# Two attentions with a set-up block: last rows and keys through Wq ahead of the keys, constants from ScalarE

## The chip, the cores and the metric

The kernel runs on one Trainium2 chip on all 8 of its cores, the same program on each; a core computes 4 of the 32 batches and no data passes between cores. A core has TensorE (PE), VectorE (DVE), ScalarE (ACT), GpSimd (POOL) and SyncE (SP), which run their own instruction lists in order and meet at semaphores, and 16 DMA engines. TensorE has a clock of two levels, 1.2 and 2.4 GHz; the granted clock in the profile is 0.5 or 1.0 for them. The metric is the device time of the slowest core in microseconds (us).

## The reference, cut to what matters

For each batch x is [128, 320], the context c is [128, 192], of which the first 124 rows are `enc` and the last 4 are `ca`; 8 heads of 40.

```
query = x @ Wq;  keyt = enc @ Wk;  valt = enc @ Wv
hs = mha(query, keyt, valt)                              # attention A
ca_q1 = einsum('btc,th->bch', ca, Wq_ca)[:, indices]     # c and h, 128 of the 192 rows
ca_hs1 = mha(ca_q1, x, x)                                # attention B
ca_hs2 = mha(ca_hs1 @ Wq, ca @ Wk_ca, ca @ Wv_ca)        # attention C, 4 keys
out = (hs + ca_hs2) @ Wout + b_out + x
```

Attention C has four keys a head. So the kernel never forms `ca_hs1 @ Wq`: it makes once, for all batches of the core, g = Wq times the masked keys `ca @ Wk_ca` ("keys through Wq") and vw = the masked values `ca @ Wv_ca` times Wout. These two, with the products `ca @ Wk_ca` and `ca @ Wv_ca` ("last rows"), are the set-up work.

## The kernel before, in words

Everything is written out by hand: each engine's block is one list, and a call's place in the list is its place in time. Wide products run in split precision: a weight or an activation is rounded to float32r ("h", by ScalarE), the rest ("l") is the difference, taken by VectorE or GpSimd, and three matmuls replace one. Last rows (L548) and keys through Wq (L559) run on plain float32, with no rounding, and so need nothing but their loads and a mask.

The start, up to the scores B of batch 1, is the part that the change touches. In the order of TensorE:

- 8 warm-up matmuls of 512 columns on zeros (L711);
- `project_first_queries` (L490 to L504): x @ Wq of batch 0 in three chunks of Wq, each as soon as it is loaded, rounded and split; the last one needs `wq_split` 3 of VectorE;
- `project_keys(0, 0, ...)`, `transpose_queries(0)`, `project_keys(0, 1, ...)`: the keys of batches 0 and 1, 20 matmuls, which need the context, Wk, and the parts of both;
- in the loop, batch 0: `scores_B`, `last_rows(0)` (keys, into a_bank), `project_values`, `scores_A`, `transpose_maxima`, `last_rows(1)` (values, into r1), `shifted_scores_B`, `keys_behind_wq` (L552), `project_queries(1)`, transposes of the scores A, `project_keys(1, 0, ...)`, `apply_probs_B`, `transpose_queries(1)`, `values_through_wout`, `scores_C`; then batch 1 starts with `scores_B(1)`.

Batches 1 to 3 follow in a fixed pattern with little idle time on TensorE.

SP issues all loads, in the order of L338 to L363: x and Wq, then context, Wk, the constants (masks and signs), c_raw (the last four rows of the context, repeated, the queries of attention B), Wv, the operands of the last rows, x of batch 1, then WqT, Wout, the second context. On VectorE `stack_queries(n)` (L997) makes the stacked bfloat16 parts of the queries of attention B in four steps; n = 0 is batch 0, n = 1 the other three. `mask_last_rows` (L1029) puts the last rows into block form, k2blk and v2blk. `max_B`, `high_maxima`, `low_maxima` make row maxima of the scores B and their parts, which TensorE transposes (L582) and VectorE adds to the queries (`fill_queries`). ScalarE rounds weights and copies PSUM banks to SBUF; `place_g` (L912) copies keys through Wq out of b_bank, which `transpose_maxima` also uses. The four steps that make q_nat (high parts, residue, middle parts, low parts) go to and fro between ScalarE and VectorE ahead of each `transpose_queries`.

## Time and profile before

| | us |
|---|---|
| median of 3 runs | 74.34 (73.71 to 74.41) |
| profiled execution | 74.45 |
| span of its slowest core (core 1) | 72.6 |
| spans of its cores | 71.3 to 72.6 |
| TensorE busy | 64.2 (88%) |
| VectorE busy | 50.8 (70%) |
| ScalarE busy | 41.2 (57%) |
| GpSimd busy | 26.9 (37%) |

The span runs from the first to the last instruction of a core; 74.45 us of the execution stand against 72.6 us of the slowest span, so 1.85 us lie around it. Busy shares of TensorE count a matmul for as long as it is in the pipeline, at either clock. The traffic of the loads fills the first 22 us; from there on DMA is nearly idle.

### The profile page before, as it was taken

How to read it: one execution, taken by the hardware profiler on the slowest of the kernel's cores; microseconds unless marked ns; L12 is line 12 of the kernel's file. 1: busy time of each engine (PE TensorE's matmuls, PEld its weight loads, DVE VectorE, ACT ScalarE, POOL GpSimd, SP SyncE). 2: the span in 40 equal slices, each digit the busy share in tenths (PEclk: the TensorE clock that was granted, in tenths of full speed). 3: DMA queues.
4: the chain of work that ended last, by engine and by line, in shares of the span. 5: the costliest groups of instructions: out<-in, count | busy, mean ns of one | idle time of the engine just before them, and what ended most of it. 6: DMA issues, size and time to landing. Idle time of an engine off the chain costs nothing.

```text
span 72.6 us, 1731 instructions; the slowest of 8 cores (71.3 to 72.6 us)
## 1 busy us (share of the span) xinstructions
PE 64.2 (88%) x620; PEld 53.6 (74%) x620; DVE 50.8 (70%) x142; ACT 41.2 (57%) x97; POOL 26.9 (37%) x47
## 2 busy tenths in 40 slices
PE   4978636999999999899999999999999998996940
PEld 1325216998899998798977998978997996893720
DVE  3063249375769998409999833999957899799950
ACT  5252448535093858997359973439990477823100
POOL 5995000000647210288490476354066466000000
PEclk9999999999999999999999999999999999999996
DMA  0968999999982000005162002000003000000023
GB/s 5 234 143 260 286 240 241 259 288 295 384 320 78 5 0 0 0 0 179 29 170 86 0 0 99 0 0 0 0 0 98 6 0 0 0 9 0 0 74 107
DMA packets 4608, 7.07 MB, mean 97 GB/s; under 512 B 840, under 2 KB 3016, under 8 KB 4600
## 3 DMA queue, kind: packets, MB, share of 16 engines
q1 hardware_dynamic: 4600, 6.96, 33.4%
q8 instruction: 5, 0.08, 0.5%
q14 instruction: 3, 0.02, 0.2%
HBM read 5.98 MB, written 0.98 MB: 96 GB/s over the span
## 4 chain that ended last, share of the span: by engine, by line
PE 55%; DVE 21%; DMA 10%; issue 4%; SPq 3%; ACT 2%; DVEq 0%
DMA wk<-in_wk 10%; PE s_bank L636 6%; PE r L473 5%; PE t_bank L645 4%; PE r L537 4%; DVE maxA L1047 4%; PE a_bank L661 4%; PE b_bank L614 3%; PE r L474 3%; PE b_bank L606 3%; DVE shift L1080 3%; PE a_bank L548 2%; PE s_bank L575 2%; SPq L340 2%; PE r L476 2%
## 5 line engine op out<-in xcount | busy, mean ns | idle before, releaser
L445 POOL TENSOR_TENSOR p_lo<-pA,p_hi 124x512 f16<-124x512 f32 x6 | 7.0, 1165 | 11.6 <-ACT p_hi L856 10.6
L1047 DVE TENSOR_REDUCE maxB<-s_bank 128x4 f32<-128x512 f32 x8 | 5.3, 679 | 2.2 <-PE s_bank L575 2.1
L419 POOL TENSOR_TENSOR x_l<-xT,x_h 128x256 fp32r<-128x256 f32 x3 | 2.2, 732 | 11.8 <-ACT x_h L793 11.6
L1047 DVE TENSOR_REDUCE maxA<-s_bank 128x4 f32<-128x496 f32 x8 | 5.3, 664 | 1.0 <-PE s_bank L636 1.0
L636 PE MATMUL s_bank<-kT,qT 64*128 64x124 f32 x64 | 5.7, 284 | 0.0
L848 ACT ACTIVATE pB<-t_bank 128x512 f32<-128x512 f32 x8 | 4.3, 592 | 2.0 <-PE t_bank L593 2.0
L1080 DVE TENSOR_TENSOR shift<-s_bank,maxA 128x496 f32<-128x496 f32 x8 | 5.4, 670 | 0.0
L645 PE MATMUL t_bank<-ident,shift 128*124 128x128 f32 x32 | 4.9, 276 | 0.3 <-DVE shift L1080 0.3
L636 PEld LDWEIGHTS s_bank<-kT,qT 64*128 64x128 f32 x64 | 4.8, 187 | 0.3 <-issue 0.2
L1025 DVE SCALAR_TENSOR_TENSOR m_st<-r,const 128x512 bf16<-128x512 f32 x4 | 3.0, 751 | 2.9 <-PE r L537 2.8
L853 ACT ACTIVATE pA<-t_bank 124x512 f32<-124x512 f32 x8 | 4.7, 592 | 0.3 <-PE t_bank L645 0.3
L856 ACT ACTIVATE p_hi<-t_bank 124x512 f16<-124x512 f32 x8 | 4.8, 597 | 0.0
L432 POOL TENSOR_TENSOR v_lo<-v_res,v_mid 124x320 bf16<-124x320 f32 x4 | 3.1, 772 | 3.9 <-ACT v_mid L793 3.9
L711 PE MATMUL s_bank<-warm 128*128 128x512 bf16 x8 | 3.6, 631 | 1.0 <-DVE warm L974 1.0
L429 POOL TENSOR_TENSOR v_res<-v_nat,v_hi 124x320 f32<-124x320 f32 x4 | 3.1, 769 | 3.7 <-ACT v_nat L793 3.6
L661 PE MATMUL a_bank<-v_hi,p_hi 124*128 124x41 bf16 x32 | 4.4, 182 | 0.0
L606 PE MATMUL b_bank<-pB,x 128*64 128x128 f32 x64 | 4.4, 278 | 0.0
L661 PE MATMUL a_bank<-v_mid,p_lo 124*128 124x41 bf16 x32 | 4.4, 181 | 0.0
L661 PE MATMUL a_bank<-v_hi,p_lo 124*128 124x41 bf16 x32 | 4.4, 180 | 0.0
L661 PE MATMUL a_bank<-v_lo,p_hi 124*128 124x41 bf16 x32 | 4.4, 180 | 0.0
L661 PE MATMUL a_bank<-v_mid,p_hi 124*128 124x41 bf16 x32 | 4.4, 180 | 0.0
L645 PEld LDWEIGHTS t_bank<-ident,shift 128*124 128x124 f32 x32 | 3.6, 139 | 0.6 <-DVE shift L1080 0.5
(192 smaller groups left out, 214.7 us busy)
## 6 DMA issues: line engine op xcount, KB each, us to landing
x<-in_x SPq DMA_DIRECT2D x4, 256.0 KB, 9.6
xT<-in_xT SPq DMA_DIRECT2D x4, 192.0 KB, 8.3
out<-y SPq DMA_DIRECT2D x4, 160.0 KB, 1.9
wq<-in_wq SPq DMA_DIRECT2D x3, 176.0 KB, 4.3
cT<-in_cT SPq DMA_DIRECT2D x2, 256.0 KB, 7.8
wqT<-in_wqT SPq DMA_DIRECT2D x1, 512.0 KB, 7.2
wout<-in_wout SPq DMA_DIRECT2D x1, 480.0 KB, 9.4
vw<-vw_parts SPq DMA_DIRECT2D x3, 160.0 KB, 3.1
```

What stands on the lines that cost most here:

```text
L445: g.tensor_tensor(m.p_lo[0:SE, u, :, :], m.pA[0:SE, u, :, :], m.p_hi[0:SE, u, :, :], ALU.subtract).then_inc(s.p_split, 1)
L473: mm(dst, act_h(k), w_h[:, k, :], start=(k == 0), stop=False)
L606: last = mm(m.b_bank[slot_rows(u), ch * S:(ch + 1) * S], m.x[:, b, 2 * ch + u, :], m.pB[:, u, ch, :], start=True, stop=True)
L636: last = mm(m.s_bank[u][:, ch * SE:(ch + 1) * SE], m.qT[slot_rows(u), b % 2, ch, :], m.kT[slot_rows(u), b // 2, ch, at:at + SE], start=Tru ...
L645: last = nc.tensor.transpose(m.t_bank[u][0:SE, ch * S:(ch + 1) * S], m.shift[:, u, ch, :], m.ident[:, :])
L661: last = mm(m.a_bank[:, h * (D + 1):(h + 1) * (D + 1)], p[0:SE, u, ch, :], val[0:SE, b % 2, h, :], start=(n == 0), stop=(n == len(pairs) - 1))
L711: mm(m.s_bank[0][:, :], m.warm[:, :], m.warm[:, 0:1].to_broadcast([128, 512]), start=True, stop=True)
L848: nc.scalar.activation(m.pB[:, u, :, :], blocks(m.t_bank[u], S, PAIRS), ACT.Exp).then_inc(s.expB_made, 1)
L853: nc.scalar.activation(m.pA[0:SE, u, :, :], blocks(m.t_bank[u], SE, PAIRS), ACT.Exp).then_inc(s.expA_made, 1)
L856: nc.scalar.activation(m.p_hi[0:SE, u, :, :], blocks(m.t_bank[u], SE, PAIRS), ACT.Exp).then_inc(s.p_hi_made, 1)
L1047: v.tensor_reduce(dst, scores, AX.X, ALU.max).then_inc(sem, 1)
L1080: v.tensor_tensor(m.shift[:, u, :, :], scores_of_A(u), over(m.maxA[:, u, :], SE), ALU.subtract).then_inc(s.shifted, 1)
```

## The change

Last rows (both) and keys through Wq go ahead of the keys of batches 0 and 1 on TensorE. Their loads stand directly behind Wq. Constants, the last mask and c_raw are issued by ScalarE, ahead of its table load. Warm-up is 18 matmuls of 256 columns, with 3 and 4 more ahead of the second and third chunk of Wq. On VectorE `stack_queries(0)` goes ahead of the last low part of Wq; `stack_queries(1)` goes to GpSimd as six steps; the context is rounded on VectorE and split on GpSimd, as is Wv. `place_g` goes ahead of the copies of the keys on ScalarE, Wout's rounding behind the first exponentials. `transpose_maxima(0)` and `shifted_scores_B(0)` go ahead of the values and the scores A.

```diff
-WARM_UP = 8
+WARM_UP, WARM_COLS = 18, 256
+WARM_BEFORE_CHUNK = (3, 4)
...
 # SP
             for k in range(NX):
                 sp.dma_start(m.wq[:, k, :], wq[:, k, :]).then_inc(s.wq_loaded[k], 16)
+            sp.dma_start(m.caT[:], caT).then_inc(s.ca_loaded, 16)
+            sp.dma_start(m.wkca[:], wkca).then_inc(s.ca_loaded, 16)
+            sp.dma_start(m.wvca[:], wvca).then_inc(s.wvca_loaded, 16)
+            sp.dma_start(m.wqT[:, 0:NX - 1, :], wqT[:, 0:NX - 1, :]).then_inc(s.wqT_loaded, 16)
+            sp.dma_start(m.wqT[SLOT:128, NX - 1, :], wqT[0:SLOT, NX - 1, :]).then_inc(s.wqT_loaded, 16)
             sp.dma_start(m.cT[:, 0, :, :], cT[0]).then_inc(s.cT_loaded[0], 16)
             sp.dma_start(m.wk[:, :, :], wk).then_inc(s.wk_loaded, 16)
-            sp.dma_start(m.const[:, :], const).then_inc(s.const_loaded, 16)
-            sp.wait_ge(s.c_zeroed, 1)
...
             sp.dma_start(m.wv[:, :, :], wv).then_inc(s.wv_loaded, 16)
...
             sp.dma_start(m.xT[:, 1, :, :], xT[1]).then_inc(s.xT_loaded[1], 16)
+            sp.dma_start(m.cT[:, 1, :, :], cT[1]).then_inc(s.cT_loaded[1], 16)
             sp.dma_start(m.x[:, 0, :, :], x[0]).then_inc(s.x_loaded[0], 16)
...
 # GpSimd
+            def stack_later_queries():
+                span = slice(1, B)
+                pool.wait_ge(s.c_loaded, 32)
+                pool.wait_ge(s.const_loaded, 16)
+                g.tensor_copy(m.c_hi[:, span, :], m.c_raw[:, span, :]).then_inc(s.c_later, 1)
...
+            def split_value_weights():
+                for k, (rows, chunks) in enumerate(((slice(0, 128), slice(0, NC - 1)), (slice(0, SLOT), slice(NC - 1, NC)))):
+                    pool.wait_ge(s.wv_rounded, k + 1)
+                    g.tensor_tensor(m.wv_l[rows, chunks, :], m.wv[rows, chunks, :], m.wv_h[rows, chunks, :], ALU.subtract
+                                    ).then_inc(s.wv_split, 1)
+
...
+            stack_later_queries()
+            split_context(0)
+            split_value_weights()
             split_x(1)
             split_context(1)
             split_values(0)
...
 # TensorE
                 for k in range(NX):
+                    if k > 0:
+                        keep_warm(WARM_BEFORE_CHUNK[k - 1])
                     pe.wait_ge(s.wq_rounded, k + 1)
...
             def transpose_maxima(b):
                 pe.wait_ge(s.max_split, b + 1)
                 wait(pe, s.weighted, b)
+                if b == 0:
+                    pe.wait_ge(s.g_placed, 2)
...
+            keep_warm(WARM_UP)
             project_first_queries()
-            pe.wait_ge(s.wk_zeroed, 4)
-            pe.wait_ge(s.wk_split, 2)
-            project_keys(0, 0, m.t_bank[0])
-            pe.wait_ge(s.wk_split, 4)
+            last_rows(0, m.wkca, m.a_bank)
             pe.wait_ge(s.ident_made, 1)
             transpose_queries(0)
-            project_keys(0, 1, m.t_bank[1])
+            last_rows(1, m.wvca, m.r1)
...
                 scores_B(b)
                 if b == 0:
-                    last_rows(0, m.wkca, m.a_bank)
+                    keys_behind_wq()
+                    pe.wait_ge(s.wk_zeroed, 4)
+                    pe.wait_ge(s.wk_split, 2)
+                    project_keys(0, 0, m.t_bank[0])
+                    pe.wait_ge(s.wk_split, 4)
+                    project_keys(0, 1, m.t_bank[1])
+                    transpose_maxima(b)
                 project_values(b)
                 if b > 0:
                     apply_probs_A(b - 1, 0)
                     apply_probs_A(b - 1, 1)
+                else:
+                    shifted_scores_B(b)
                 scores_A(b, range(2))
...
 # ScalarE
+            act.dma_start(m.const[:, :], const).then_inc(s.const_loaded, 16)
+            at = HEAD_MASK + (NX - 1) * HEADS
+            act.dma_start(m.last_mask[SLOT:128, :], const[0:SLOT, at:at + HEADS]).then_inc(s.last_mask_loaded, 16)
+            act.wait_ge(s.c_zeroed, 1)
+            for slot in range(2):
+                at = SLOT * slot + D
+                act.dma_start(m.c_raw[at:at + NM * T, :, :], c_rows).then_inc(s.c_loaded, 16)
             act.wait_ge(s.p3_zeroed, 1)
...
             for k in range(NC):
                 copy(m.wv_h[:, k, :], m.wv[:, k, :], s.wv_rounded)
+            round_x(1)
+            place_g()
             copy_keys(0, 0, m.t_bank[0])
-            copy_queries(0)
             copy_keys(0, 1, m.t_bank[1])
-            round_x(1)
             round_context(1)
...
 # VectorE
+            stack_first_queries()
+            low_part(m.wq, m.wq_h, m.wq_l, NX, s.wq_rounded, s.wq_split, SCALE, range(NX - 1, NX))
             key_residue(0)
-            low_key_weights(1)
             low_key_part(0)
-            stack_queries(0)
             stack_keys(0)
-            low_weights(m.wv, m.wv_h, m.wv_l, NC, s.wv_rounded, s.wv_split, slice(0, SLOT))
+            mask_last_rows(0, m.a_bank, m.k2blk)
+            dve.wait_ge(s.cT_loaded[0], 16)
+            v.tensor_copy(m.c_h[:, 0, :, :], m.cT[:, 0, :, :]).then_inc(s.c_rounded, 1)
             max_B(0, 0)
```

How TensorE's list stands behind the first queries. Before:

```order
L498 MATMUL r<-wq_h,x_h 128x352 [waits x_split,wq_rounded]
L503 MATMUL r<-wq_l,x_h 128x352 [waits wq_split]
L526 MATMUL t_bank<-c_h,wk_h 128x256 [waits c_low,c_split,wk_split,wk_zeroed]
L527 MATMUL t_bank<-c_h,wk_l 128x256
L528 MATMUL t_bank<-c_l,wk_h 128x256
```

and, further on in the same list:

```order
L575 MATMUL s_bank<-m_st,c_st 128x512 [waits c_stacked,m_stacked,ones_made,ident_bf_made]
L575 MATMUL s_bank<-m_st,c_st 128x512
L548 MATMUL a_bank<-caT,wkca 128x16 [waits ca_loaded]
L548 MATMUL a_bank<-caT,wkca 128x16 x5
L473 MATMUL r<-wv_h,c_h 124x320 [waits wv_split,wv_zeroed,qT_copied,c_split,c_low]
```

In the changed kernel, the same place in TensorE's list:

```order
L535 MATMUL r<-wq_l,x_h 128x352 [waits wq_split]
L581 MATMUL a_bank<-caT,wkca 128x16 [waits ca_loaded]
L581 MATMUL a_bank<-caT,wkca 128x16 x5
L569 MATMUL r<-ident,q_nat 128x128 [waits m_placed,q_copied,ident_made]
L569 MATMUL r<-ident,q_nat 128x128 x3
L581 MATMUL r<-caT,wvca 128x16 [waits wvca_loaded,ca_loaded]
L581 MATMUL r<-caT,wvca 128x16 x5
L607 MATMUL s_bank<-m_st,c_st 128x512 [waits c_stacked,m_stacked,ones_made,ident_bf_made]
L607 MATMUL s_bank<-m_st,c_st 128x512
L591 MATMUL b_bank<-k2blk,wqT 128x128 [waits kv2_masked,wqT_zeroed,wqT_loaded]
L591 MATMUL b_bank<-k2blk,wqT 128x128 x11
L558 MATMUL t_bank<-c_h,wk_h 128x256 [waits c_low,c_split,wk_split,wk_zeroed]
```

Last rows of the keys (`caT,wkca`) and of the values (`caT,wvca`), and keys through Wq (`k2blk,wqT`), now stand between the last chunk of the first queries and the first matmul of the keys (`c_h,wk_h`), which waited there alone.

How VectorE's list stands from the low parts of Wq (wq_l) on. Before:

```order
L992 SCALAR_TENSOR_TENSOR wq_l<-wq,wq_h 128x352 [waits wq_rounded] x2
L992 SCALAR_TENSOR_TENSOR wq_l<-wq,wq_h 64x352 [waits wq_rounded]
L1165 TENSOR_TENSOR c_l<-cT,c_h 128x256 [waits c_rounded]
L1168 TENSOR_TENSOR c_h<-cT,c_h 64x256
L1174 SCALAR_TENSOR_TENSOR wk_l<-wk,wk_h 128x4x40 [waits wk_rounded]
L1174 SCALAR_TENSOR_TENSOR wk_l<-wk,wk_h 64x4x40
L1014 TENSOR_TENSOR m_res<-r,m_parts 128x32 [waits m_hi_made]
L1174 SCALAR_TENSOR_TENSOR wk_l<-wk,wk_h 128x4x40 [waits wk_rounded]
L1174 SCALAR_TENSOR_TENSOR wk_l<-wk,wk_h 64x4x40
L1019 TENSOR_TENSOR m_parts<-m_res,m_parts 128x8x4 [waits m_mid_made]
L1002 CAST c_hi<-c_raw 128x128 [waits const_loaded,c_loaded]
```

In the changed kernel, from behind the first two low parts of Wq on:

```order
L1039 CAST c_hi<-c_raw 128x128 [waits const_loaded,c_loaded]
L1041 SCALAR_TENSOR_TENSOR c_res<-c_hi,const,c_raw 128x128 [waits c_step]
L1044 CAST c_mid<-c_res 128x128 [waits c_step]
L1046 SCALAR_TENSOR_TENSOR c_st<-c_mid,const,c_res 128x128 [waits c_step]
L1029 SCALAR_TENSOR_TENSOR wq_l<-wq,wq_h 64x352 [waits wq_rounded]
L1051 TENSOR_TENSOR m_res<-r,m_parts 128x32 [waits m_hi_made]
L1056 TENSOR_TENSOR m_parts<-m_res,m_parts 128x8x4 [waits m_mid_made]
L1062 SCALAR_TENSOR_TENSOR m_st<-r,const 128x512 [waits qT_made]
L1077 TENSOR_TENSOR k2blk<-a_bank,const 128x128 [waits kv2_made]
L1077 TENSOR_TENSOR k2blk<-a_bank,const 128x128
L1077 TENSOR_TENSOR k2blk<-a_bank,last_mask 128x128 [waits last_mask_zeroed,last_mask_loaded]
L1228 CAST c_h<-cT 128x512 [waits cT_loaded0]
```

The four steps on c_raw stand ahead of the last low part of Wq (64x352), the masking of the last rows ahead of the rounding of the context, and the maxima of the scores B behind that; the parts of Wk have gone behind the maxima.

VectorE's list behind the two shifts of the scores A of batch 0 and the three maskings of v2blk, before:

```order
L1237 COPY g<-const 128x32 [waits g_zeroed]
L1002 CAST c_hi<-c_raw 128x384 [waits const_loaded,c_loaded]
L1004 SCALAR_TENSOR_TENSOR c_res<-c_hi,const,c_raw 128x384 [waits c_step]
L1007 CAST c_mid<-c_res 128x384 [waits c_step]
L1009 SCALAR_TENSOR_TENSOR c_st<-c_mid,const,c_res 128x384 [waits c_step]
L1179 TENSOR_TENSOR v_l<-v2blk,v_h 128x256 [waits v2_rounded]
L1181 TENSOR_TENSOR v_h<-v2blk,v_h 64x128
L1014 TENSOR_TENSOR m_res<-r,m_parts 128x32 [waits m_hi_made]
L1187 SCALAR_TENSOR_TENSOR wout_l<-wout,wout_h 128x640 [waits wout_rounded]
L1187 SCALAR_TENSOR_TENSOR wout_l<-wout,wout_h 64x320 [waits wout_rounded]
L1019 TENSOR_TENSOR m_parts<-m_res,m_parts 128x8x4 [waits m_mid_made]
L1025 SCALAR_TENSOR_TENSOR m_st<-r,const 128x512 [waits qT_made]
```

and in the changed kernel, from the second shift on:

```order
L1117 TENSOR_TENSOR shift<-s_bank,maxA 128x496 [waits maxA_made]
L1051 TENSOR_TENSOR m_res<-r,m_parts 128x32 [waits m_hi_made]
L1210 TENSOR_TENSOR v_l<-v2blk,v_h 128x256 [waits v2_rounded]
L1212 TENSOR_TENSOR v_h<-v2blk,v_h 64x128
L1056 TENSOR_TENSOR m_parts<-m_res,m_parts 128x8x4 [waits m_mid_made]
L1218 SCALAR_TENSOR_TENSOR wout_l<-wout,wout_h 128x640 [waits wout_rounded]
L1218 SCALAR_TENSOR_TENSOR wout_l<-wout,wout_h 64x320 [waits wout_rounded]
L1062 SCALAR_TENSOR_TENSOR m_st<-r,const 128x512 [waits qT_made]
```

The masking of v2blk and the four steps on 384 columns are no longer behind the second shift, and the low part that q_nat waits for (`m_parts`) stands ahead of Wout's two.

## Rows read from the trace of the kernel before

**Rows 1.** Page, head: the slowest core and the range of spans.

```profile
span 72.6 us, 1731 instructions; the slowest of 8 cores (71.3 to 72.6 us)
```

**Rows 2.** Page, part 2: GB/s moved in 40 slices of 1.8 us.

```profile
GB/s 5 234 143 260 286 240 241 259 288 295 384 320 78 5 0 0 0 0 179 29 170 86 0 0 99 0 0 0 0 0 98 6 0 0 0 9 0 0 74 107
```

**Rows 3.** Chain that ended last: start us, us, what.

```profile
2.58 0.43 SPq L341
...
3.05 7.29 DMA wk<-in_wk
10.37 0.48 ACT wk_h L793
10.87 0.56 DVE wk_l L1174 x2
...
14.00 0.85 PE r L537 x4
...
30.08 0.44 PE t_bank L645 x4
```

**Rows 4.** Timeline of PE, core 1: start us, us, engine, line, out<-in [idle before <-releaser].

```profile
8.99 0.66 PE L503 MATMUL r<-wq_l,x_h 128*128 128x352 f32 x1
11.53 0.55 PE L526 MATMUL t_bank<-c_h,wk_h 128*128 128x256 f32 x1 [1.88 <-DVE wk_l L1174]
...
16.80 0.39 PE L575 MATMUL s_bank<-m_st,c_st 64*128 64x512 bf16 x2
17.12 1.51 PE L548 MATMUL a_bank<-caT,wkca 96*128 96x16 f32 x12
18.48 0.39 PE L473 MATMUL r<-wv_h,c_h 128*124 128x320 f32 x1
...
22.27 2.94 PE L559 MATMUL b_bank<-k2blk,wqT 128*128 128x128 f32 x24
24.97 0.41 PE L473 MATMUL r<-wq_h,x_h 128*128 128x352 f32 x1
...
26.71 0.36 PE L526 MATMUL r<-c_h,wk_h 128*128 128x256 f32 x1
...
28.07 1.09 PE L606 MATMUL b_bank<-pB,x 128*64 128x128 f32 x16
29.45 0.63 PE L537 MATMUL r<-ident,q_nat 128*128 128x128 f32 x4 [0.28 <-ACT q_nat L793]
...
32.46 0.39 PE L575 MATMUL s_bank<-m_st,c_st 64*128 64x512 bf16 x2
```

**Rows 5.** Stretch of core 2: us, busy of PE, PEld, DVE, ACT, POOL, PEclk, DMA, GB/s.

```profile
11.50:14.00 2.50, 2.50 (x15) 2.50 (x13) 1.12 (x5) 1.81 (x5) 0.00 (x0) 0.50 1.07 293
```

**Rows 6.** Timeline of DVE, core 1.

```profile
8.42 0.52 DVE L992 SCALAR_TENSOR_TENSOR wq_l<-wq,wq_h 64x352 fp32r<-64x352 f32 x1 [1.40 <-ACT wq_h L793]
...
12.05 0.21 DVE L1002 CAST c_hi<-c_raw 128x128 bf16<-128x128 f32 x1
...
12.94 0.35 DVE L1009 SCALAR_TENSOR_TENSOR c_st<-c_mid,const,c_res 128x128 bf16<-128x128 bf16 x1
...
17.22 1.29 DVE L1047 TENSOR_REDUCE maxB<-s_bank 128x4 f32<-128x512 f32 x2 [0.79 <-PE s_bank L575]
...
18.85 0.17 DVE L1063 TENSOR_TENSOR max_parts<-maxB,max_parts 128x8 bf16<-128x8 f32 x1
...
23.91 0.35 DVE L1002 CAST c_hi<-c_raw 128x384 bf16<-128x384 f32 x1
...
25.93 0.62 DVE L1009 SCALAR_TENSOR_TENSOR c_st<-c_mid,const,c_res 128x384 bf16<-128x384 bf16 x1
```

**Rows 7.** Timeline of POOL, core 1.

```profile
18.06 0.73 POOL L419 TENSOR_TENSOR x_l<-xT,x_h 128x256 fp32r<-128x256 f32 x1 [11.62 <-ACT x_h L793]
```

**Rows 8.** Timeline of ACT, core 1.

```profile
26.70 1.23 ACT L793 ACTIVATE g<-b_bank 64x512 f32<-64x512 f32 x2
```

**Rows 9.** DMA issues: out<-in, count, KB each, median us from issue to landing.

```profile
wv<-in_wv SPq DMA_DIRECT2D x1, 320.0 KB, 7.2
```

146 lines of the change are left out of this document (70 added, 76 removed).

## The prediction

> **What bounds the kernel now.** I read the spans first, then the chain of waits, TensorE's timeline, the timelines of the engines that feed it, and the loads. The slowest core takes 72.6 us, the fastest 71.3, with the same work [rows 1]. The chain of waits begins with the load of Wk, 7.29 us from its issue, goes over ScalarE's rounding (0.48) and VectorE's low parts (0.56) [rows 3], and from there on stays mostly on TensorE. So what is saved ahead of `scores_B(1)` on TensorE, at 32.46 [rows 4], should show in the end.
>
> In that stretch three things cost time on core 1. First, the last matmul of the first queries starts at 8.99 and lasts 0.66, to 9.65, and the keys start at 11.53: 1.88 us of idle time, ended by the low parts of Wk [rows 4]. Second, from 11.53 to 16.80 TensorE does the keys in two halves and four transposes, 5.27 us. Later a half of the keys takes 26.71 to 28.07, 1.36 us, and four transposes 0.44 instead of 0.85 [rows 3, 4]: at that pace the same work is 2 x 1.36 + 0.44 = 3.16 us, so 2.1 us are a low clock. Core 2 shows it in the granted clock: 0.50 of 2.4 GHz, so 1.2 GHz, from 11.50 to 14.00 [rows 5]. On core 1 I take the level from the pace of the matmuls. Before the keys it had idled. Third, a wait of 0.28 for q_nat at 29.45 [rows 4]. That makes 1.88 + 2.1 + 0.28 = 4.26 us that a better order could recover.
>
> **The change, part by part.** TensorE's list up to `scores_B(1)` holds the same products in another order, so I start from 4.26 us and take off the new stalls.
>
> *Work in the gap.* Last rows take 1.36 us at the high clock (17.12 to 18.48) and keys through Wq 2.70 (22.27 to 24.97) [rows 4]; two scores B take 0.32 (16.80 to 17.12). From 9.65 on, all at the high clock, the new order is 1.36 + 0.44 + 1.36 + 0.32 + 2.70 = 6.2 us, so TensorE would be ready for the keys at 15.8. At the low clock last rows take 1.36 x 0.85 / 0.44 = 2.6 [rows 3, 4], by the ratio of the transposes; no row shows last rows at the low clock, and the ends are 1.36 and 2.6. The transposes need q_nat: its four short copies start at 9.65, now ahead of the roundings of Wk, and hide behind the last rows.
>
> *Which clock.* The warm-up grows to 18 x 256 columns, 7 small matmuls fill the waits between the chunks of Wq, and the 1.88 us of idle time go. I expect the clock to come up by about 12 to 13 us on the worst core and earlier on most. For the slowest core I therefore charge the first last rows and the transposes at the low clock: 2.6 + 0.85 against 1.36 + 0.44 is 1.65 us more, and it is ready for the keys at 17.5. I choose this and not 15.8 because the metric is the slowest of eight cores. The 7 small matmuls may each push a chunk by up to 0.2 us; the last chunk is set by its load, so I cost them nothing but 0.1 us, which I leave in the range.
>
> *Loads.* Sizes follow from the shapes. Up to and including Wk the queue held 1296 KB, now it holds 2543 KB (xT, Wq, last rows 492, WqT 640, context 256, Wk 320), the constants' 114 KB counted in neither. The extra 1247 KB, 1277 thousand bytes, at the 240 to 288 GB/s of the slices between 9 and 16 us [rows 2] are 4.4 to 5.3 us. Wk landed at 3.05 + 7.29 = 10.34 [rows 3], so it lands at 14.7 to 15.7. The context, one load ahead, comes 1.1 to 1.4 us earlier, near 14. Wv, 320 KB, is one load behind Wk and comes 1.1 to 1.4 us later, by 17.1.
>
> *VectorE ahead of the keys.* The copy of the context (below 0.6 us, as the four steps on a quarter of c_raw take 12.05 to 13.29 in all [rows 6]), then first maxima to their low parts, 17.22 to 19.02, 1.8 us, then the first low parts of Wk, 0.56 [rows 3, 6]: from 14.0 that ends at 17.0. GpSimd splits the context in two steps of about 0.73 [rows 7] and is done by 16.1. Both lie before 17.5, so the keys start at 17.5 and this stall is 17.5 - 15.8 = 1.7 us against the ideal, all of it clock. Were the clock high throughout, loads and VectorE would hold the keys until about 16.6 to 17.0.
>
> *Behind the keys.* `transpose_maxima` now waits for `place_g`, 1.23 us on ScalarE [rows 8] behind Wv's rounding; g is made at 17.5 and placed by 18.8 to 19.6, while the keys end at 17.5 + 2 x 1.2 = 19.9 to 20.2. It is hidden, and costs up to 0.5 us if Wv is late. On VectorE 2.6 us of `stack_queries(1)`, 23.91 to 26.55 [rows 6], leave the path to q_nat; without that TensorE would catch up with VectorE and get nothing. What VectorE has left behind the scores A is about as long as TensorE's list there; I charge 0.2 us for both places.
>
> *The stacking on GpSimd.* No row shows its multiply there. Its subtraction takes 0.73 us for 256 columns [rows 7], 1.1 for 384, so six steps take 3 us if casts cost half and 6.6 if all cost the same. It starts when c_raw has landed and hides in the 11.62 us for which GpSimd was idle [rows 7]; even from 9.4 it ends at 16.0. Cost nothing, with the context's split at 17.5 as the late end.
>
> *ScalarE's four issues* at 0.43 us each [rows 3] put its table load 1.7 us later. The end of the queries hangs on the last chunk of Wq, whose low part starts at 8.42 after 1.40 us of idle time [rows 6]; a delay of the first roundings is taken up there. Nothing; at most 0.3.
>
> A row and a rule pull apart on these loads. The slices show 143 GB/s in the third and 260 in the fourth [rows 2], so the start is not plainly full. The Trainium skill, DMA: Bandwidth & Descriptors, section Issuing engines are not separate DMA queues, says that loads issued from several engines run on the same 16 DMA engines and interleave, and that only issue time is saved. By that rule the 114 KB would take 0.5 us from Wq at 240 GB/s, and the sum would be 0.5 us worse; by the row, nothing.
>
> **Sum.** 4.26 - 1.65 - 0.2 = 2.4 us. From the profiled execution's 74.45 that is 72.05; its time lies 0.11 above the median of the runs, 74.34, so I forecast 72.0 us. Its own range: 71.2 (high clock from 9.65, keys held by loads to 16.8), 70.9 if the loads come at their earliest too, to 73.0.
>
> **The rivals.** *The clock stays low through the set-up work.* Last rows move only 16 columns each, and the small matmuls are short; nothing in the trace shows that these bring the clock up. For it: the warm-up and the queries of before left core 1 at the low pace at 11.53, and core 2 at 0.50 [rows 4, 5]. Against it: the rise on core 1 came within 5.3 us of unbroken work. Then last rows 2.6, transposes 0.85, last rows 2.6, scores B 0.6 and keys through Wq 2.70 x 0.85 / 0.44 = 5.2 put the keys at 21.5, 4.0 us behind the forecast: 76.0, or 75.4 if the clock rises in the last third. It is slower than before once keys start later than about 19.9. Chance 0.13.
>
> *A wait on VectorE takes the place of the one removed.* The first stacking, 1.24 us, now stands ahead of the last low part of Wq, which started at 8.42 after an idle time of 1.40 [rows 6]. It fits in there if c_raw has landed by 7.0. If it lands 7.2 us after its issue near 2.2, as Wv did [rows 9], at 9.4, the low part starts at 10.7, and the last matmul of the queries and all behind it is 2.2 us late: 74.2, no change. Against it: it is issued behind 18 KB only in its own queue. Chance 0.12.
>
> *The loads for the keys are late.* With 180 to 200 GB/s instead of 240 to 288, Wk lands at 16.7 to 17.4, Wv at 18 to 18.6; the keys start near 18.6 and the maxima wait for `place_g`: 73.3. Chance 0.13.
>
> **How the numbers follow.** Forecast 0.62; faster than before by over 1% needs less than 73.6, and 1% is about what a measurement can tell. Faster: 0.62 + 0.13 = 0.75, less 0.02 for the slow tail of the late loads. Same: 0.12 + 0.02. Slower: 0.13. The range goes from 70.9 to 74.2: it takes in the forecast's own range, the late loads and the late c_raw, and leaves out the low clock and some of the tails.
>
> **What would show it.** In the changed kernel: last rows (L581) start within 0.2 us of the first queries' end near 9.7, or, by the second rival, VectorE waits for a load ahead of c_hi. Keys through Wq (L591) take 2.7 us and not 5. The first matmul of the keys (L558) starts near 17.5 on the slowest core and below 17 on others; what releases it tells loads from VectorE. `scores_B(1)` starts near 30.0 instead of 32.46. Wrong would be a granted clock of 0.5 beyond 15 us, or a TensorE that gains 2.4 us by then and waits for VectorE's or ScalarE's q_nat afterwards.

## The result, and the profile after

The changed kernel takes 77.94 us (median of 4 runs, 77.56 to 78.53), against 74.38 for the kernel before in the same comparison (73.71 to 74.45). The ratio is 1.056, with a 95% interval of 1.044 to 1.067: slower, where 72.0 was forecast with a range of 70.9 to 74.2. The ratios leave out executions that fell in a slower state of the chip, which shows as a lower TensorE clock on some cores; as this clock is also what the change moves, the medians count every execution.

The page of the profiled run (77.67 us), head, PEclk of part 2 and part 4:

```profile
span 75.9 us, 1768 instructions; the slowest of 8 cores (72.2 to 75.9 us)
...
PEclk9999755555569999999999999999999999999999
...
DMA wq<-in_wq 8%; PE b_bank L591 6%; PE s_bank L670 4%; PE r L503 4%; DVE maxA L1084 3%; DVE shift L1117 3%; PE t_bank L679 3%; PE r L581 3%; PE a_bank L581 3%; PE r L569 3%; PE b_bank L640 3%; PE r L504 2%; PE b_bank L648 2%; ACT p_hi L899 2%; PE a_bank L695 2%
```

Before, the spans lay between 71.3 and 72.6 [rows 1]; now they spread to 75.9, and the slowest core has the low clock from within the fifth slice to within the twelfth, 8 to 22 us. The chain of waits no longer begins with Wk [rows 3] but with a chunk of Wq. The chain on core 4 (start us, us, what):

```profile
1.64 6.24 DMA wq<-in_wq
7.91 0.51 ACT wq_h L827
8.47 0.57 issue
9.04 0.46 DVE c_hi L1039
9.53 1.12 DVE c_res L1041
10.67 0.48 DVE c_mid L1044
11.17 0.35 DVE c_st L1046
11.52 0.75 DVE wq_l L1029
12.31 0.66 PE r L535
12.97 2.37 PE a_bank L581 x12
15.35 0.93 PE r L569 x4
16.28 2.37 PE r L581 x12
18.65 0.54 PE s_bank L607 x2
19.20 4.33 PE b_bank L591 x24
23.53 0.12 PE t_bank L558
```

Read from the top: the second chunk of Wq lands at 7.88 and is rounded; VectorE then does its low part (the stretch called issue), and the whole first stacking ahead of the last low part of Wq; only then do the first queries end (L535), at 12.97 where 9.7 was forecast. Behind that every piece is TensorE's own: last rows 2.37 us each, keys through Wq 4.33. The chain counts each piece from the end of the one before, so it has the keys (L558) at 23.53, 6.0 us behind the forecast 17.5; their first matmul starts at 23.29. Of the 6.0 us, 3.3 are gone before the set-up work begins; 0.9 come from last rows and transposes (5.67 against the 4.81 charged), 0.2 from the scores B (0.54 against 0.32) and 1.6 from keys through Wq (4.33 against 2.70).

`scores_B(1)` starts on this core at

```profile
35.72 0.39 PE L607 MATMUL s_bank<-m_st,c_st 64*128 64x512 bf16 x2
```

and 32.46 before [rows 4]: 3.26 later, and the profiled time is 3.22 longer. All of the loss lies ahead of that point. From the keys on it is 12.4 us, as forecast (17.5 to 30.0). The clock of this core did not fall in the set-up work: it was down by 8.6, after TensorE had waited 1.33 us for the second chunk, and came back at 22. Cores 5 to 7 lost it at 8 to 9 as well.

Core 3 got its chunk in time. Its TensorE timeline and its stretches (columns: us, busy of PE, PEld, DVE, ACT, POOL, PEclk, DMA share, GB/s):

```profile
9.93 0.43 PE L535 MATMUL r<-wq_l,x_h 128*128 128x352 f32 x1 [0.20 <-DVE wq_l L1029]
10.20 1.41 PE L581 MATMUL a_bank<-caT,wkca 96*128 96x16 f32 x12
11.93 0.63 PE L569 MATMUL r<-ident,q_nat 128*128 128x128 f32 x4 [0.32 <-ACT q_nat L827]
12.39 1.73 PE L581 MATMUL r<-caT,wvca 96*128 96x16 f32 x12
...
14.59 5.49 PE L591 MATMUL b_bank<-k2blk,wqT 128*128 128x128 f32 x24
19.73 0.55 PE L558 MATMUL t_bank<-c_h,wk_h 128*128 128x256 f32 x1
```

```profile
11.00:13.00 2.00, 1.68 (x17) 1.61 (x16) 0.60 (x2) 0.78 (x3) 1.82 (x3) 1.00 1.00 311
13.00:15.00 2.00, 2.00 (x12) 1.52 (x12) 1.58 (x6) 1.50 (x4) 1.23 (x2) 0.58 1.06 307
15.00:17.00 2.00, 2.00 (x11) 2.00 (x11) 1.93 (x5) 1.17 (x3) 1.84 (x4) 0.50 1.00 356
```

There the clock is up when the set-up work begins and goes down in it: 1.00 until 13, then 0.50 (1.2 GHz). TensorE was busy without a pause from 11.93 on; since 10.20 it had done two rows of 16-column products and four transposes, with one wait of 0.32 us. Cores 0 to 2 lost the clock at 11.5 to 12.5, but each of them had also waited some 1 us between 8 and 10. Keys through Wq take 5.49 us instead of 2.94 [rows 4].

Two suspects stand on these traces: late and slow steps ahead of the first queries' end, and the clock behind it.

### The profile page after: what moved, and what is told of

It reads as the page before. It is cut to its first block, busy times and chain, and to the rows that moved or that the text cites. A ratio compares the mean times of both kernels' runs of the same rounds, so it can differ in the third digit from the quotient of the medians.

```text
span 75.9 us, 1768 instructions; the slowest of 8 cores (72.2 to 75.9 us)
## 1 busy us (share of the span) xinstructions
PE 67.1 (88%) x637; PEld 57.2 (75%) x637; DVE 50.5 (67%) x135; ACT 40.0 (53%) x96; POOL 35.8 (47%) x57
## 4 chain that ended last, share of the span: by engine, by line
PE 53%; DVE 24%; DMA 8%; ACT 6%; issue 4%; SPq 1%
DMA wq<-in_wq 8%; PE b_bank L591 6%; PE s_bank L670 4%; PE r L503 4%; DVE maxA L1084 3%; DVE shift L1117 3%; PE t_bank L679 3%; PE r L581 3%; PE a_bank L581 3%; PE r L569 3%; PE b_bank L640 3%; PE r L504 2%; PE b_bank L648 2%; ACT p_hi L899 2%; PE a_bank L695 2%
## 5 line engine op out<-in xcount | busy, mean ns | idle before, releaser
L497 PE MATMUL s_bank<-warm 128*128 128x256 bf16 x25 | 5.6, 403 | 1.0 <-DVE warm L1011 1.0
L405 POOL TENSOR_TENSOR c_l<-cT,c_h 128x256 fp32r<-128x256 f32 x2 | 1.5, 726 | 8.9 <-DVE c_h L1228 4.6
L497 PEld LDWEIGHTS s_bank<-warm 128*128 128x128 bf16 x25 | 3.2, 141 | 2.4 <-DVE warm L1011 1.0
L591 PEld LDWEIGHTS b_bank<-k2blk,wqT 128*128 128x128 f32 x24 | 4.2, 276 | 0.4 <-issue 0.4
L591 PE MATMUL b_bank<-k2blk,wqT 128*128 128x128 f32 x24 | 4.4, 364 | 0.0
```

The costliest lines, as they stand in the source:

```text
L497: mm(m.s_bank[0][:, 0:WARM_COLS], m.warm[:, :], m.warm[:, 0:1].to_broadcast([128, WARM_COLS]), start=True, stop=True)
L591: last = mm(m.b_bank[:, ch * 128:(ch + 1) * 128], m.wqT[:, j, ch * 128:(ch + 1) * 128], m.k2blk[:, j, :], start=(j == 0), stop=(j == NX - 1))
```

## The experiments

All medians are to be read against 74.4 to 74.6 for the kernel before in the same comparisons, and 77.9 for the changed one. "Granted clock" is the PEclk of the profiled run.

### The order on VectorE, and GpSimd beside it

The last low part of Wq goes back ahead of the first stacking:

```diff
-            stack_first_queries()
             low_part(m.wq, m.wq_h, m.wq_l, NX, s.wq_rounded, s.wq_split, SCALE, range(NX - 1, NX))
+            stack_first_queries()
```

> The changed kernel with two lines of VectorE swapped: the last low part of Wq ahead of the first stacking of c_raw. Theory VectorE (the stacking, 2.4 us on the slowest core, holds back the last low part and with it all of TensorE): the last matmul of the first queries comes 2 to 2.5 us earlier on slow cores, and the time falls by 1.0 to 2.0 us, to 76.0 to 77.0. Theory clock alone (the low clock from 8 to 22 us is the loss): the last matmul moves, but the time falls by no more than 0.5 us, 77.4 or more.

Measured: 77.08 us, ratio 1.034 (1.028 to 1.039). The queries' last product started at 9.2 to 9.7 on six cores and at 10.95 and 11.32 on the two whose chunk was late. The order costs some 0.9 us; the clock still fell on all cores, between 7 and 13.

In the next kernel GpSimd's stacking of the later queries waits for VectorE's last low part:

```diff
                 span = slice(1, B)
+                pool.wait_ge(s.wq_split, 3)
                 pool.wait_ge(s.c_loaded, 32)
```

> The changed kernel with one wait more: GpSimd's stacking of the later c_raw starts only when the last low part of Wq is made. Theory contention (VectorE's steps take 2.4 us instead of 1.25 because GpSimd works beside them): VectorE's four steps take 1.2 to 1.4 us and the time falls by 0.5 to 1.2 us, to 76.7 to 77.4. Theory order alone (VectorE's steps are long for another reason, as the clocks of the loads): the steps stay at 2.0 us or more and the time stays at 77.9, or rises where GpSimd's splits come late.

Measured: 77.48 us (77.14 to 78.37), 0.5 below the changed kernel's median, with spreads that overlap: a gain is not shown. But VectorE's steps show what GpSimd does to them. On core 4 of this kernel, without GpSimd beside them:

```profile
7.92 0.35 DVE L1042 SCALAR_TENSOR_TENSOR c_res<-c_hi,const,c_raw 128x128 f32<-128x128 bf16 x1
8.30 0.23 DVE L1045 CAST c_mid<-c_res 128x128 bf16<-128x128 f32 x1
```

In the changed kernel the same two took 1.12 and 0.48 (chain above), while GpSimd ran these (core 4 too):

```profile
8.16 1.25 POOL L427 TENSOR_SCALAR c_res<-c_hi,const 128x384 f32<-128x384 bf16 x1
9.49 0.99 POOL L430 TENSOR_TENSOR c_res<-c_res,c_raw 128x384 f32<-128x384 f32 x1
10.55 0.50 POOL L433 CAST c_mid<-c_res 128x384 bf16<-128x384 f32 x1
```

So the term "the stacking on GpSimd, cost nothing" was sized by when GpSimd is free, and what it lengthened were VectorE's steps.

### Where the constants are issued

The issues of the constants, the last mask and c_raw (four in all) go back from ScalarE to SyncE, directly behind Wq and not to their old place behind Wk:

```diff
+            sp.dma_start(m.const[:, :], const).then_inc(s.const_loaded, 16)
+            sp.dma_start(m.last_mask[SLOT:128, :], const[0:SLOT, at:at + HEADS]).then_inc(s.last_mask_loaded, 16)
...
+                sp.dma_start(m.c_raw[at:at + NM * T, :, :], c_rows).then_inc(s.c_loaded, 16)
             sp.dma_start(m.caT[:], caT).then_inc(s.ca_loaded, 16)
...
-            act.dma_start(m.const[:, :], const).then_inc(s.const_loaded, 16)
...
```

> The changed kernel with the constants, the last mask and the two loads of the raw context issued by SyncE again, directly behind Wq, instead of by ScalarE; all else as changed. Theory A (issuing them from ScalarE costs something: it holds the table load and the rounding of x back, 4.43 us against 3.54, and puts 114 KB among the chunks of Wq, whose second chunk landed at 6.2 instead of 4.3 on core 4): the rounding of x ends near 3.6, chunk 2 of Wq is rounded by 6.1 on all cores, the last low part of Wq ends about 0.5 to 1.5 us earlier on the slow cores, the time falls by 0.5 to 1.5 us from 77.9 to 76.4 to 77.4. Theory B (the late chunk and the late start are covered, since the clock and the VectorE steps decide): within 0.4 us of the changed kernel, 77.5 to 78.3. If the raw context now lands later than 9.0, the stacking starts later and it is slower than the changed kernel.

Measured: 75.67 us (75.53 to 76.24), ratio 1.017 (1.011 to 1.023): 2.3 us of the 3.5 are gone with four issues moved. The intervals of this ratio and the changed kernel's do not touch. ScalarE on core 4 of the changed kernel:

```profile
1.73 1.15 ACTq L909 DMA_DIRECT2D c_raw<-in_c_rows  x2
2.91 1.28 ACT L911 ACT_TABLE_LOAD   x1 [2.91 <-issue]
...
4.44 0.52 ACT L827 ACTIVATE x_h<-xT 128x384 fp32r<-128x384 f32 x1
...
7.91 0.50 ACT L827 ACTIVATE wq_h<-wq 128x352 fp32r<-128x352 f32 x1 [2.56 <-DMA wq<-in_wq]
```

and with the loads on SyncE:

```profile
3.69 0.52 ACT L834 ACTIVATE x_h<-xT 128x384 fp32r<-128x384 f32 x1 [1.47 <-DMA xT<-in_xT]
...
5.86 0.50 ACT L834 ACTIVATE wq_h<-wq 128x352 fp32r<-128x352 f32 x1 [0.76 <-DMA wq<-in_wq]
```

On this core the rounding of x starts 0.75 us earlier and that of the second chunk 2.05; over all cores the third chunk is rounded at 6.2 to 6.9 where it was at 7.6 to 8.7. Both parts of theory A hold, and the landing of the chunks is the larger. But this edit does more than undo the change: in the kernel before the third chunk was rounded at 7.1 to 7.9. The four issues on SyncE also put the large loads behind Wq later, wkca's issue from 3.06 to 5.00 on core 4, which leaves fewer loads beside Wq. So the 2.3 us are the worth of this whole order of the loads, not the price of ScalarE's issues alone; no run here tells the two apart in the changed kernel. The queries' last product started at 9.35 to 9.83 on all eight cores, in the changed kernel at 9.5 to 12.3. VectorE then waits for c_raw on all cores, on core 0 for 0.29 us, to 7.60: a little of the second rival.

The same issues moved to ScalarE in the kernel before, one part of the change alone:

> The kernel before with one part of the change alone: constants, last mask and the raw context issued from ScalarE at the start instead of from SyncE behind Wk. Theory A (issuing on ScalarE costs by itself: the rounding of x 0.8 us later, the second chunk of Wq up to 1.6 us later on some cores): rounding of x at 4.4 instead of 3.6, the queries' last product at 9.3 to 11 instead of 8.2 to 9.1 on cores with a late chunk, 0.7 to 2 us slower, 75.2 to 76.5. Theory B (it costs only in the changed kernel, whose loads behind Wq are others, and the keys, which wait for VectorE at 11 to 11.5, hide it here): 74.5 within 0.4. Forecast of the prediction: at most 0.3.

Measured: 75.99 us, ratio 1.014 (1.009 to 1.018). Its chain on core 5 begins, as before, with Wk, now with 8.01 us to landing where it was 7.29 [rows 3]:

```profile
3.07 8.01 DMA wk<-in_wk
```

Wk comes 0.7 us later, with 114 KB more loaded ahead of it. The rounding of x stood at 4.5 instead of 3.4 to 3.6, the keys at 11.1 to 12.6 instead of 11.0 to 11.6. Theory A holds: the issues on ScalarE alone cost 1.0 us by the ratio, 1.4 by the medians. The Trainium skill, DMA: Bandwidth & Descriptors, section Issuing engines are not separate DMA queues, says that loads issued from several engines share the same DMA engines and interleave. The trace agrees: the third chunk of Wq was rounded at 8.1 in the mean of the cores where it was at 7.6, so 0.5 us later, which is what I had worked out by that rule before I took the row's nothing. On single cores the delay was more, up to 1.2 us, and the metric is the slowest core.

### Does taking products away help?

Half of the products of last rows and two thirds of keys through Wq are left out (`for k in range(1)`, `for j in range(1)`), first in the changed kernel, then in the kernel before:

> The changed kernel with half of the products left out in both last rows (only the first chunk of the contracted dimension, 6 passes instead of 12) and two thirds in keys through Wq (only the first chunk, 8 passes instead of 24); outputs differ from the reference by that. On core 4 at the low clock this takes 1.2 + 1.2 + 2.9 = 5.3 us from TensorE's path ahead of the keys. Theory A (that path is the loss, behind it everything follows): scores_B(1) starts near 31.5 to 32.3 on all cores, held by VectorE's steps ahead of the keys, time 72.5 to 74.5. Theory B (the keys are held by VectorE's chain ahead of them and not by TensorE's thin products): the keys start no more than 1 us earlier than before the cut (22.3 or later on the slow cores), time 76.5 or more.

> The kernel before with the same products left out as in the kernel run beside it (half in the last rows, two thirds in keys through Wq), at their old places behind the keys, at the high clock. They took 1.36 + 1.36 + 2.7 us there; 0.7 + 0.7 + 1.8 = 3.2 us go. Theory A (on the path there too, at their high-clock price): 74.6 - 3.2 = 71.4, scores_B(1) near 29.3. Theory B (beside VectorE's work there, as place of cover): 0 to 1.5 us less, 73.1 to 74.6. The difference between this pair tells what is left of the change when the thin products are nearly away: if the changed kernel with them cut is still 1.5 us or more above this one, the rest of the change (VectorE's and GpSimd's work, the loads) is a loss of its own; if it is within 0.5 us or below, the loss was the thin products ahead of the keys.

Measured: 77.72 us (75.76 to 78.38) and 74.21 (ratio to the kernel before 0.994, 0.991 to 0.998). In the kernel before theory B holds: 3.2 us of products at their old places gave 0.3 back, and on two cores the clock fell a second time, at 24. In the changed kernel some 5 us of products, as estimated for core 4, went from the path and the time stayed; its theory B has the time, but not the start of the keys, which moved by more than 1 us. The two kernels stand 3.5 us apart, so most of the loss is not the length of these products. Core 4:

```profile
9.10 0.66 PE L530 MATMUL r<-wq_h,x_h 128*128 128x352 f32 x1 [1.99 <-ACT wq_h L827]
...
17.38 2.08 PE L591 MATMUL b_bank<-k2blk,wqT 128*128 128x128 f32 x8
21.34 0.55 PE L558 MATMUL t_bank<-c_h,wk_h 128*128 128x256 f32 x1 [1.89 <-DVE wk_l L1205]
21.69 0.42 PE L559 MATMUL t_bank<-c_h,wk_l 128*128 128x256 f32 x1
```

The keys started 1.95 us earlier than with all products (23.29) but ran at the low pace themselves, 0.42 a matmul instead of 0.28; the granted clock was 0.50 from 7 to 24 us. Neither theory A (the thin products' length) nor B (VectorE alone) gives this: idle time came in the products' place, the low stretch went on into the keys, and the time was given back. Part of that idle time is VectorE's: on all eight cores the keys waited 0.6 to 2.0 us for its low parts of Wk, which took 3.18 us on core 4 beside GpSimd.

### Holding the clock

Fillers are the change's own warm-up products, 256 columns wide. First, in the changed kernel, two behind each of the first five products of both last rows:

```diff
                         last = mm(bank[:, j * BT:(j + 1) * BT], ...
+                        if j * NC + k < NX * NC - 1:
+                            keep_warm(2)
```

> The changed kernel with two warm-up matmuls of 256 columns on zeros behind each of the first five products of both last rows, 20 in all. Theory clock (last rows stream 16 columns each and do not keep the clock up): granted clock 1.0 through most of 10 to 20 us, keys through Wq 2.7 us instead of 4.2 to 5.1; the fillers cost 2.1 us at the high clock, so the time is 76.0 to 77.5. Theory idle gaps (only the gaps between groups let the clock fall): the clock is as low as in the changed kernel, the fillers cost 4.3 us at the low clock, and the time is 79.5 to 82.

Measured: 80.7 us (79.32 to 81.41). Cores 0, 2 and 6 kept 1.00 throughout, the other five ran at the low pace, four of them from the queries on, while TensorE waited for the late chunk and VectorE; there a product with its two fillers takes 0.67 us instead of 0.36. On the three high cores the keys still started at 19.6 to 19.9, held by VectorE's low parts of Wk.

Second, in the kernel before: the change's warm-up, and 12 fillers in the idle gap ahead of the keys, then the warm-up alone.

> The kernel before, its order kept, with the warm-up of the changed kernel (18 matmuls of 256 columns, 3 and 4 ahead of the second and third chunk of Wq) and 12 more in the gap ahead of the keys. Theory clock: keys of batches 0 and 1 run at the high clock (2.7 us in all instead of 4.5), the fillers fit into the gap at the high clock (1.3 us of 1.9): 72.5 to 73.3. Theory that such matmuls do not hold the clock: 12 of them take 2.6 us at the low clock, 0.7 more than the gap, 74.4 to 75.5.

> The kernel before with nothing changed but the warm-up: 18 products of 256 columns instead of 8 of 512, and 3 and 4 of them ahead of the second and third chunk of Wq, as in the change. Theory A (TensorE's fillers among the chunks are no part of the loss): 74.6 within 0.5; the gap of some 2 us ahead of the keys is still there and the clock still falls to 0.5 in it or behind it on most cores. Theory B (fillers among the chunks hold the clock into the keys): most cores keep a granted clock of 1.00, the keys' low-clock cost of up to 2 us goes, 73.0 to 74.0. Theory C (they cost the queries time and are part of the loss of 3.6 us): the queries' last product later than 9.6 and 75.0 or more.

Measured: 73.98 us, ratio 0.990 (0.985 to 0.994), and 74.62, ratio 0.997 (0.992 to 1.002). The change's warm-up is neither gain nor loss; filling the gap is a gain on seven cores of the profiled execution (scores_B(1) at 30.4 to 31.2). On the eighth the clock fell behind a wait for wvca:

```profile
15.64 2.54 PE L557 MATMUL a_bank<-caT,wkca 96*128 96x16 f32 x12 [1.40 <-DMA wvca<-in_wvca]
```

The change's own separate wait for wvca, added there, takes this one away:

> The kernel before with the change's warm-up, 12 fillers in the gap ahead of the keys (73.98 alone), and one thing of the change more: the first last rows wait only for their own two loads, not for the load of wvca too. In the run with fillers alone core 4 sat idle for 1.40 us ahead of the first last rows, for wvca, its clock fell and its span was 76.9 against 70.4 to 71.3 on the others. Theory A (that wait starts these falls): fewer executions with a core beyond 73, median 73.0 to 73.7. Theory B (it falls there for another reason, since the second product alone waits then): as before that edit, 73.8 to 74.2, with single executions beyond 76.

Measured: 73.26 us (73.08 to 75.72), ratio 0.982 (0.976 to 0.987): a gain of 1.8% without moving the set-up work at all. What the separate wait adds to the fillers is not clear of noise, as the two intervals just overlap, and one of the six executions still had a core 2 us behind the others.

### The two repairs together, and the clock on top

First the loads on SyncE and the last low part of Wq first, in one kernel:

> The changed kernel with both edits that helped it: constants, last mask and raw context issued by SyncE behind Wq (75.67 alone, against 77.94), and VectorE's last low part of Wq ahead of the first stacking (77.08 alone). Theory A (what the order on VectorE costs is the wait that the late second chunk of Wq made, and the loads' edit has taken that away): the two do not add up, 75.2 to 75.7, with the queries' last product at 9.0 to 9.5. Theory B (they are separate losses of 2.3 and 0.9 us and add up): 74.6 to 74.9. What is then left against the kernel before, at 74.5, is the thin products at the low clock: the granted clock still 0.50 for 6 to 10 us on each core somewhere between 10 and 21 us, last rows 2.4 to 2.6 us each, keys through Wq 4.2 to 5.5.

Measured: 75.96 us, ratio 1.016 (1.010 to 1.022), no better than 75.67. The first queries now end at 7.8 to 8.6, and TensorE idles for the next load. Core 0, then core 2:

```profile
10.71 2.73 PE L588 MATMUL a_bank<-caT,wkca 96*128 96x16 f32 x12 [2.36 <-DMA wkca<-in_wkca]
...
17.21 4.74 PE L598 MATMUL b_bank<-k2blk,wqT 128*128 128x128 f32 x24
21.71 0.37 PE L565 MATMUL t_bank<-c_h,wk_h 128*128 128x256 f32 x1
```

```profile
13.36 4.42 PE L598 MATMUL b_bank<-k2blk,wqT 128*128 128x128 f32 x24 [0.28 <-DMA wqT<-in_wqT]
17.54 0.37 PE L565 MATMUL t_bank<-c_h,wk_h 128*128 128x256 f32 x1
```

The clock fell at 10 on core 0, at 13 on core 2, whose keys started at 17.54 and scores_B(1) at 30.00, the forecast's 17.5 and 30.0. That core 2 meets the forecast's times is luck: its first queries end 1.7 us earlier than forecast, it then waits 1.5 us for wkca, and its low clock falls on keys through Wq (1.5 us more than forecast) and not on the first last rows.

The same kernel, with keys through Wq between the two halves of the keys:

> As the first kernel of this group, and keys through Wq moved behind the first half of the keys (its copies by ScalarE behind the copy of that half). Theory A (the thin products of keys through Wq run at the low clock because nothing but thin products and idle time precede them; behind wide products they run at the high clock): keys start at 17.0 to 18.5, held by VectorE's low parts of Wk, keys through Wq take 2.7 to 3 us, maxima transposed near 20.5 to 21.5, 73.5 to 74.7. Theory B (the clock is low there whatever precedes, and the idle time ahead of the keys that comes instead keeps it low): keys through Wq 4.2 us or more, and 75.2 or more. Theory C (the wait of the keys for VectorE now opens a gap as large as what was moved): equal to the first kernel within 0.3 us.

Measured: 79.88 us, ratio 1.067 (1.061 to 1.074), so theory B holds. Keys did start at 16.5 to 18.2 on seven cores, but TensorE idled ahead of them instead, 2.3 to 3.1 us and 3.91 on core 2, so that keys and keys through Wq (3.81 us there) met the low clock, and the products moved now stand behind the keys' start. The transposed maxima waited 0.23 to 0.27 us for the copy of g (1.23 us long).

Next, in the kernel with the two repairs, 10 fillers in the gap ahead of the first last rows; then also one filler behind each of the first five products of both; then also GpSimd's wait from above:

```diff
+            keep_warm(10)
             last_rows(0, m.wkca, m.a_bank)
```

> The changed kernel with constants issued by SyncE and the last low part of Wq first (75.96), and 10 fillers of 256 columns (1.1 us at the high clock) ahead of the first last rows, where TensorE stood idle 0.7 to 2.4 us for wkca in that kernel. Theory A (the clock falls for the idle time there, as it does in the gap ahead of the keys in the kernel before): the granted clock stays 1.00 to about 16 on most cores, as on cores 2 and 3 of that kernel, whose keys started at 17.54 and 17.64 and scores_B(1) at 30.00 and 30.15; 73.5 to 74.8. Theory B (a row of 16-column products lets the clock fall by itself, as on core 3 of the changed kernel, where TensorE was busy from 9.9 on and the clock fell at 13.3): the fall only moves from 10 to 11 to 13, and with it the low stretch over keys through Wq; 75.3 to 76.3.

> As the kernel above it, and one filler of 256 columns behind each of the first five products of both last rows (10 x 0.11 = 1.1 us more on TensorE's path). Both theories expect the high clock to hold where neither idle time nor thin products alone are left. Theory A (the clock is what the forecast lacked): last rows 1.4 + 0.5 us each, keys through Wq 2.7 to 3 us, keys at 17.3 to 18.5, scores_B(1) at 30 to 31, all cores near 71, 73.0 to 74.3; keys are then held by VectorE's low parts of Wk and not by TensorE. Theory C (this place cannot hold the clock with fillers: with two fillers for each product, in the changed kernel, five of eight cores fell, though three kept it): 76 or more, with the fall between 8 and 13 on half of the cores.

> As the kernel above it, and GpSimd's stacking of the later queries waits for VectorE's last low part of Wq. In the changed kernel VectorE's c_res and c_mid took 0.48 to 1.10 and 0.47 to 0.58 us beside GpSimd's steps, 0.35 and 0.23 where GpSimd waited. If these steps reach the path (they end at 9.4, and the key residue behind them holds the transposes of the queries): 0.2 to 0.5 us less than the kernel above. If not, as that kernel within 0.3 us; if GpSimd's own work (context and value weights split behind it, later by 1 us) is late for the keys, slower.

Measured: 74.43 us, ratio 1.001 (0.997 to 1.006); 73.94, ratio 0.987 (0.982 to 0.993); 73.22, ratio 0.982 (0.978 to 0.986). The intervals of the last two overlap, and in the third c_res still took 0.60 us on core 4: the last low part stands ahead of the stacking here, so GpSimd starts beside it all the same. The worth of that wait is not shown. In the first, core 5 kept the clock and core 1 lost it at 12, among 16-column products, with TensorE at work without a pause since 10.26, but a wait of 1.03 us for wkca just before. Core 5, then core 1:

```profile
13.51 2.92 PE L598 MATMUL b_bank<-k2blk,wqT 128*128 128x128 f32 x24
16.55 0.36 PE L565 MATMUL t_bank<-c_h,wk_h 128*128 128x256 f32 x1
```

```profile
12.10 2.51 PE L588 MATMUL r<-caT,wvca 96*128 96x16 f32 x12
...
15.07 4.80 PE L598 MATMUL b_bank<-k2blk,wqT 128*128 128x128 f32 x24
19.63 0.37 PE L565 MATMUL t_bank<-c_h,wk_h 128*128 128x256 f32 x1
```

They are 3.1 us apart at the keys and 2.5 in their spans (69.8 and 72.3). Idle time alone does not part the cores: from 8 to 14 us both core 0 and core 2 waited 0.5 us in all, and core 0 kept the clock while core 2 lost it at 14. Both theories hold a part: filling the idle time moved the fall back and spared cores 0, 5 and 6 of the profiled execution, filling the rows too brought all of its cores to 1.00 in the third kernel (in the second, core 1 fell at 20, behind waits of 1.69 and 0.67 us for VectorE). With the clock held the next bound stood out there: VectorE's four low parts of Wk, on core 0 and core 4.

```profile
15.89 1.02 DVE L1209 SCALAR_TENSOR_TENSOR wk_l<-wk,wk_h 128x160 fp32r<-128x160 f32 x4
```

```profile
17.08 3.20 DVE L1209 SCALAR_TENSOR_TENSOR wk_l<-wk,wk_h 128x160 fp32r<-128x160 f32 x4
```

On core 4 GpSimd split the values' weights from 17.03 to 18.79, on core 0 only from 17.17, behind them. One wait settles it, with the fillers and, beside it, without:

```diff
+            pool.wait_ge(s.wk_split, 4)
             split_value_weights()
```

> As the best kernel so far (73.22: constants by SyncE, low part first, gap and rows filled, GpSimd's later stacking behind the last low part of Wq), and GpSimd waits for VectorE's four low parts of Wk before it splits the values' weights. There the four low parts took 1.01 to 1.02 us on the cores where GpSimd stood still beside them, 1.7 to 2.5 where it came in halfway and 3.20 and 3.34 on cores 4 and 1, where it split throughout; their keys started at 19.07 and 19.39, those of the others at 16.5 to 17.5. Theory A (VectorE beside GpSimd is the next bound, now that the clock is held): the four steps take about 1.0 us on every core, keys at 16.5 to 17.9, no span beyond 71.2, 72.2 to 72.9. Theory B (the value weights' split, 1.7 us and now behind them, comes late for the first values, which followed the transposed maxima at once): TensorE waits for wv_l near 19.5, up to 0.8 us, and the gain is given back: 73.0 to 73.6.

> The changed kernel with constants by SyncE and the low part first (75.96), and both waits of GpSimd (later stacking behind the last low part of Wq, value weights behind the low parts of Wk), but no filler beyond those of the change. Theory A (without the clock the order on GpSimd is worth nothing, since TensorE reaches the keys last, by its thin products at the low clock): 75.6 to 76.2, keys at 19 to 22 on most cores. Theory B (GpSimd beside VectorE is a loss of its own there too): 75.0 to 75.5.

Measured: 72.30 us (71.97 to 72.63), ratio 0.970 (0.966 to 0.974), the best kernel of the study; and 76.41 (75.40 to 76.78), ratio 1.019 (1.011 to 1.027). The page head of the best kernel, and its slowest core's steps:

```profile
span 70.1 us, 1809 instructions; the slowest of 8 cores (69.2 to 70.2 us)
```

```profile
16.73 1.02 DVE L1210 SCALAR_TENSOR_TENSOR wk_l<-wk,wk_h 128x160 fp32r<-128x160 f32 x4
```

They take 1.01 to 1.02 us on every core, the keys start at 16.5 to 17.4 and scores_B(1) at 29.0 to 30.0. Without fillers the same order is worth nothing (76.41 against 75.96, the intervals overlap): TensorE is last at the keys there.

## Why the prediction was wrong

- **What bounds the kernel.** Right: what moves ahead of `scores_B(1)` moves the end by as much, 3.26 against 3.22 us in the changed kernel. Of the 4.26 us, 2.5 were had: with all repairs scores_B(1) comes at 29.97 on the slowest core, and the kernel lands at 72.3. That this is near the forecast is luck: the kernel pays for 20 fillers, which the sum did not have, and no core of its profiled execution pays for the low clock, for which the sum charged 1.65. And of the 2.2 us by which it beats the kernel before, 1.3 come from fillers and one split wait in the old order (73.26).
- **Which clock.** The step that failed first. I expected the clock to come up by 12 to 13, put its being low down to the idle time ahead of the keys, and charged 1.65 us. In the kernel before it had fallen on six cores between 7 and 9, among the waits for the chunks and ahead of that gap. In the changed kernel it was high when the first last rows began on cores 0 to 3 and fell 1.1 to 3.1 us later, at 11.5 to 13.3; on cores 4 to 7 it was down from 8 to 9 on and stayed down until late in keys through Wq. On core 4 last rows, transposes and keys through Wq cost 2.5 us beyond the charge. The rival "the clock stays low through the set-up work", at 0.13, gave 5.2 us for keys through Wq and 75.4 to 76.0; measured are 4.1 to 5.1, from one piece's start to the next as in that sum, and 75.7 once the constants are issued by SyncE. It was this rival, and I had its reason in hand (16 columns, nothing in the trace that shows they bring the clock up) and still took the "rise within 5.3 us of unbroken work", which was work of 256 columns.
- **ScalarE's four issues, nothing, at most 0.3.** Wrong: 1.0 to 1.4 us in the kernel before, and 2.3 in the changed kernel against an order that also holds the large loads back. I priced only the table load and argued that the last chunk takes the delay up. But the loads themselves delayed the chunks of Wq, the third by 0.5 us in the mean.
- **The second rival** (VectorE's stacking ahead of the last low part, 0.12, for 74.2) named the right place, not the cause: c_raw was down by 7.5, but on core 4 the late second chunk held VectorE until 9.04, and the stacking then took 2.4 us instead of 1.24. Its order is worth 0.9 us (77.08).
- **The stacking on GpSimd, nothing.** Its duration was inside my bounds (6.0 us against 3 to 6.6), its effect on VectorE was not thought of; what that effect costs in time stayed within the noise. The same effect of the other work given to GpSimd, the split of the values' weights, which the sum does not name, was worth 0.9 us once the clock held (73.22 to 72.30).
- **Loads.** Nearly right: Wk at 14.4 to 14.6 on cores 4 and 0 (14.7 to 15.7 said), Wv at 15.3 to 16.3. The sum of the sizes had a slip: the 2543 KB include the constants' 114 KB, which were to be left out; the loads named make 2428 KB, so 1132 KB more than before, and at the same 240 to 288 GB/s that puts Wk at 14.4 to 15.2. The third rival, late loads for the keys, did not occur.
- **VectorE ahead of the keys** by 17.0: nearly right where GpSimd stands still (all four low parts done by 16.9 to 17.8 in the best kernel), but up to 20.3 beside it.
- **Behind the keys.** Right: 12.4 us from the keys to scores_B(1), 12.5 said, and g was copied in time. Only the wait of 0.28 us for q_nat, counted among the 4.26, did not go: it is 0.42 on core 4.

The loss of 3.5 us adds up so: 2.3 the place of the four issues (0.9 of it can instead be had back on VectorE's order; the two do not add), 1.2 what remains with them repaired, where the low clock eats more than the filled gap gave. That the clock is what eats it is shown by the fillers: from 75.96 to 74.43 to 73.94 us, with ratios whose intervals do not touch, and nothing else changed. Why some cores lose the clock at 7, others at 13 and some not at all in the same kernel stays open, beyond the waits that differ between them.

## What to carry to other kernels

Work moved into an idle gap gains what the gap was worth only if TensorE's clock also holds through it: look at what the products moved are and at the waits around them, and price everything behind them at both levels. Loads issued from another engine "for free" are paid by the loads already on the way; move them behind what the first stage needs. And when work goes to GpSimd, list the VectorE steps that will run beside it and who waits for those.
